# One split tile less on TensorE, more of the low parts on VectorE, and the fourth store moved

**Trace summary.** The page is one execution under the profiler, slowest core; times in us unless marked ns, Lnnn a source line. Parts: engine busy times, 40 slices in busy tenths (PEclk is TensorE's granted clock), DMA queues, the critical chain, the costliest instruction groups (busy, mean ns, idle before and its releaser), DMA issues.

```text
span 773.4 us, 7945 instructions
## 1 busy us (share of the span) xinstructions
PE 731.3 (95%) x2542; PEld 456.6 (59%) x2542; DVE 675.1 (87%) x515; ACT 399.6 (52%) x570; POOL 576.2 (75%) x452
## 2 busy tenths in 40 slices
PE   0796899999999999999999999999999999999997
PEld 0343466566666666566666666566666666666755
DVE  1226799999999999999999999999999999999794
ACT  1014445656545655656555556556545566555563
POOL 6776678888778887888778887888778877544342
PEclk9999999999999999999999999999999999999999
DMA  4578799989878777788778787888877877875500
GB/s 124 135 182 192 175 215 205 216 207 214 193 168 192 183 186 182 185 214 213 175 165 195 186 193 171 206 212 193 176 176 191 193 182 180 212 203 123 130 1 1
DMA packets 101838, 136.21 MB, mean 176 GB/s; under 512 B 73147, under 2 KB 79726, under 8 KB 89860
## 3 DMA queue, kind: packets, MB, share of 16 engines
q1 hardware_dynamic: 91252, 131.75, 70.2%
q0 software_dynamic: 10240, 2.64, 3.7%
q10 hardware_dynamic: 304, 1.31, 0.7%
HBM read 127.46 MB, written 8.20 MB: 175 GB/s over the span
## 4 chain that ended last, share of the span: by engine, by line
PE 82%; POOL 6%; DMA 4%; DVE 3%; issue 3%; ACT 1%; SPq 0%; DVEq 0%; POOLq 0%
PE cur L545 16%; PE cur L554 13%; PE cur L555 13%; PE cur L525 13%; PE cur L528 10%; PE cur L561 7%; PE cur L535 6%; POOL emb L184 6%; DMA near<-x_dram 3%; PE mlp_ps L582 2%; DVE zr L468 2%; PE mlp_ps L590 1%; DVE zs L463 0%; DVE z L455 0%; DVE z_lo L476 0%
## 5 line engine op out<-in xcount | busy, mean ns | idle before, releaser
L184 POOL DMA_INDIRECT emb<-table,ids_sb x320 | 305.1, 953 | 84.5 <-issue 68.8
L193 POOL TENSOR_TENSOR z_plo<-zr,z_hi 128x1024 fp32r<-128x1024 f32 (+1 forms) x128 | 270.9, 2117 | 101.7 <-ACT z_hi L328 64.0
L323 ACT ACTIVATE z_hi<-zs 128x1024 fp32r<-128x1024 f32 x128 | 131.6, 1028 | 227.8 <-DVE zs L463 227.8
L554 PE MATMUL cur<-z_hi,w_hi 128*128 128x512 f32 x480 | 241.0, 502 | 0.0
L468 DVE TENSOR_TENSOR zr<-feat_rep,factor 128x1536 f32<-128x1536 f32 x128 | 223.3, 1745 | 0.0
L555 PE MATMUL cur<-z_hi,w_lo 128*128 128x512 f32 x480 | 190.0, 396 | 0.0
L476 DVE TENSOR_TENSOR z_lo<-zs,z_hi 128x1024 fp32r<-128x1024 f32 x128 | 155.3, 1213 | 11.3 <-PE cur L561 11.3
L463 DVE TENSOR_TENSOR zs<-feat_rep,factor 128x1024 f32<-128x1024 f32 x128 | 156.3, 1221 | 9.6 <-ACT factor L348 6.0
L545 PE MATMUL cur<-zr,w_sb 128*128 128x512 f32 x320 | 159.5, 596 | 4.4 <-DVE zr L468 4.1
L328 ACT ACTIVATE z_hi<-zr 128x1024 fp32r<-128x1024 f32 (+1 forms) x128 | 121.5, 949 | 40.1 <-DVE zr L468 35.7
L525 PE MATMUL cur<-z,w_sb 117*128 117x512 f32 x256 | 117.7, 603 | 7.5 <-DVE z L449 7.5
(11 more groups left out here) (51 smaller groups left out, 348.3 us busy)
## 6 DMA issues: line engine op xcount, KB each, us to landing
feat_rep<-x_dram SPq DMA_DIRECT2D x32, 1280.0 KB, 8.5
hid_rep<-h_dram SPq DMA_DIRECT2D x31, 1024.0 KB, 12.8
near<-x_dram SPq DMA_DIRECT2D x32, 936.0 KB
own<-x_dram SPq DMA_DIRECT2D x32, 234.0 KB
hop<-x_dram SPq DMA_DIRECT2D x32, 234.0 KB
emb<-table,ids_sb POOLq DMA_INDIRECT x320
h_dram<-act SPq DMA_DIRECT2D x30, 128.0 KB, 4.2
x_dram<-emb SPq DMA_DIRECT2D x32, 80.0 KB
```

The costliest lines, as they stand in the source:

```text
L184: nc.gpsimd.indirect_dma_start(emb[q][:, g, :], None, table, bass.IndirectOffsetOnAxis(ids_sb[:, k:k + 1], 0)).then_inc(gathered[q], 16)
L193: nc.gpsimd.tensor_tensor(z_plo[k % PLO_BUFS][:, 0:POOL_LO[t], :], zr[n % ZR_BUFS][:, 0:POOL_LO[t], :], z_hi[n % HI_BUFS][:, DVE_LO[t]:SPL ...
L323: nc.scalar.activation(z_hi[n % HI_BUFS][:, 0:DVE_LO[t], :], zs[:, 0:DVE_LO[t], :], ACT.Copy).then_inc(hi_made, 1)
L554: nc.tensor.matmul(cur1[:], w1_hi[:, S_AT[t] + s, :], z_hi[n % HI_BUFS][:, s, :], start=False, stop=False)
```

**Starting point.**

| | value |
|---|---|
| profiled execution | 775.23 us, span 773.4 us |
| mean granted clock of TensorE | 0.996 |
| PE busy | 731.3 us (95%) |
| VectorE busy | 675.1 us (87%) |
| GpSimd busy | 576.2 us (75%) |
| ScalarE busy | 399.6 us (52%) |
| DMA | 136.21 MB, mean 176 GB/s |
| plain layer-1 matmuls (L545) | x320 |
| split layer-1 matmuls by z_hi (L554, L555) | x480 each |
| VectorE zs, 128x1024 (L463) | x128, mean 1221 ns |
| VectorE zr, 128x1536 (L468) | x128, mean 1745 ns |
| VectorE z_lo, 128x1024 (L476) | x128, mean 1213 ns |
| GpSimd z_plo (L193) | x128, mean 2117 ns |

**Reference program.**

```python
e = stack([tbl_f[ids[:, f]] for f in range(39)])             # (1024, 39, 16)
z0 = einsum('bid,bjd->bdij', e, e).reshape(B, D, 39 * 39)
cur0 = relu(einsum('bdk,kl->bld', z0, W0))                    # L = 128
next_h, direct0 = split(cur0, 2, axis=1)                      # 64 each
z1 = einsum('bid,bjd->bdij', e, next_h).reshape(B, D, 39 * 64)
cur1 = relu(einsum('bdk,kl->bld', z1, W1))
z = sum(concatenate([direct0, cur1], axis=1), axis=-1)        # (1024, 192)
h = relu(concatenate([z, dense_ctx], 1) @ W_top1 + b_top1)    # 208 -> 512
h = relu(h @ W_top2 + b_top2)                                 # 512 -> 256
y = h @ W_top3                                                # 256 -> 1
```

**Patch.** DVE_LO goes from (2, 2, 2, 2) to (2, 2, 2, 3) and POOL_LO from (2, 2, 2, 1) to (2, 2, 1, 0), so a unit has 14 split tiles and 6 plain ones in place of 15 and 5. The fourth group has no GpSimd part; ScalarE's relu of layer 1 waits for lo_used in place of plo_used. GpSimd gathers four whole units (40 gathers, before 46) ahead of its first z_plo. The store of unit 3 moves from before the loads of unit 2 to the start of the loop. The zs tile in PSUM has three banks in place of two, and the last row of the MLP is put in the third.

```diff
-DVE_LO = (2, 2, 2, 2)
-POOL_LO = (2, 2, 2, 1)
+DVE_LO = (2, 2, 2, 3)
+POOL_LO = (2, 2, 1, 0)
...
-FIRST_GATHERS, POOL_GATHERS = 46, (2, 3, 3, 4)
+FIRST_UNITS, POOL_GATHERS = 4, (2, 3, 3, 4)
...
-        y_ps = cur0[0:1, 0:RS]
+        y_ps = zs[0:1, 2, 0:RS]
...
-            for k in range(FIRST_GATHERS):
+            for k in range(FIRST_UNITS * FG):
                 gather(k)
-            k = FIRST_GATHERS
+            k = FIRST_UNITS * FG
...
             store_x(2)
-            store_x(3)
             load_pair(2)
             load_hidden(1)
             load_feat(1)
             for u in range(UNITS):
-                if 0 < u and u + 3 < UNITS:
+                if u + 3 < UNITS:
                     store_x(u + 3)
...
             def relu1(u):
-                act.wait_ge(plo_used, NPOOLED * (u + 1))
+                act.wait_ge(lo_used, TJ * (u + 1))
...
                 round_hi(u, 3)
-                round_phi(u, 3)
...
                     for s in range(DVE_LO[t]):
-                        last = nc.tensor.matmul(cur1[:], w1_hi[:, S_AT[t] + s, :], z_lo[n % LO_BUFS][:, s, :], start=False, stop=False)
+                        last = nc.tensor.matmul(cur1[:], w1_hi[:, S_AT[t] + s, :], z_lo[n % LO_BUFS][:, s, :], start=False,
+                                                stop=t == TJ - 1 and s == DVE_LO[t] - 1)
                     last.then_inc(lo_used, 1)
-                    if t == TJ - 1:
-                        pool_lo(u, t)
```

More of the change, by code:

```diff
@@ L534, in pool_lo @@
                 for s in range(POOL_LO[t]):
-                    last = nc.tensor.matmul(cur1[:], w1_hi[:, S_AT[t] + DVE_LO[t] + s, :], z_plo[k % PLO_BUFS][:, s, :], start=False, stop=t == TJ - 1 and s == POOL_LO[t] - 1)
+                    last = nc.tensor.matmul(cur1[:], w1_hi[:, S_AT[t] + DVE_LO[t] + s, :], z_plo[k % PLO_BUFS][:, s, :], start=False, stop=False)
                 last.then_inc(plo_used, 1)
```

**Effect.** The kernel now needs 0.92% more time.

The kernel takes 782.73 us (median of 15, 777.96 to 784.05) against 775.23 us before (15 runs, 771.22 to 778.13): a ratio of 1.0092, interval 1.0077 to 1.0107, so it is slower by 0.9%, about 7 us. The forecast was 775.6 us in 771 to 780. The profiled execution took 783.08 us, span 781.2 us, against a span of 773.4: 7.8 us to explain.

What follows compares the result with a forecast made beforehand. The prediction took TensorE to bound the steady stretch and summed +5.2 us (TensorE's plain tile) + 0.6 (VectorE, last two units) - 5.4 (start) to near zero: 775.6 us, range 771 to 780.

Steps and rivals of the forecast that it cites:

- what bounds the kernel: Steady stretch, 400 to 700 us: TensorE sets the pace, busy 300 of 300 us, VectorE 287 with short waits.
- the price of the tile: Layer 1 on TensorE: plain tile 0.86 us, split tile 0.70; one tile turned plain costs 0.16 us a unit.
- the count of units: TensorE's 0.16 us a unit was charged for all 32 units, +5.2 us on the path.
- VectorE's extra 0.53 us a unit: VectorE: zs and z_lo of the fourth group one tile longer, zr one shorter; fits in about 0.9 us idle a unit.
- The 0.6 us set aside for the last two units: Last two units, where VectorE leads: its longer operations may add some 0.6 us.
- GpSimd's lost work pays nothing: GpSimd loses more than 2 us of z_plo work a unit; PE hardly waits for it, so no gain.
- That takes back about 5 us: Start, unit 2: near load without unit 3's store ahead ends VectorE's 5.36 us wait; about 5 us gained, at most 6.5.
- the gain itself: Start of the kernel: the earlier near load of unit 2 was entered in the sum as -5.4 us.
- 7 us sooner: Start, sync queue: without unit 3's store ahead, the near load of unit 2 can go some 7 us sooner.
- The way to a slower kernel: Start: the earlier load can crowd the first hid_rep load, making 779 us; slower by over 0.5% had chance 0.24.

**Why the prediction was wrong.**

The forecast was 775.6 us, a price of 5.2 us for TensorE and 0.6 for VectorE against a gain of 5.4 at the start; the kernel took 782.73 us. The main cause of the slowdown is two costs of like size. TensorE, which is full in the steady stretch (300 of 300 us), pays 0.15 to 0.16 us a unit (32 of the 1024 samples) for one more plain tile: 3.9 us over the last 25 of the 32 units, of the 7.8 us between the traces. And the start, where the store of unit 3 was moved and 40 gathers in place of 46 came first, was forecast as a gain of 5.4 us and was a loss of 4.2 us by unit 6 (units are counted from 0).

With the tile change alone the kernel took 776.88 us, a ratio of 1.0047 to the kernel before; with the start change alone 780.87 us, a ratio of 1.0092, as large as that of the whole change. The two do not add up: in the traces the start costs 5.4 us where it was changed alone, with TensorE waiting for GpSimd's z_plo, and 4.2 us in the whole change, where GpSimd has fewer of them to make.

**Right: what bounds the kernel, and the price of the tile.** The forecast had 0.86 us for a plain tile against 0.70 for a split one, 0.16 us a unit, and the units drifted by 0.15 to 0.16. With VectorE's extra tile kept but the tile left split on TensorE, the drift was gone and the kernel took 773.56 us, 0.9989 of the time before. The Trainium skill, FP8 and Floating Point Precision, section TensorE Precision Notes, says that true FP32 takes 4 passes through the array. If all passes took the same time, an estimate from that page puts a plain tile at 4/3 = 1.33 times a split one of three passes; the trace has 0.86 to 0.70 us, 1.23 times, in two records for a plain tile and not four.

**Slightly off: the count of units.** The sum took 32 units, 5.2 us. The first six wait for DMA and not for TensorE, and absorb theirs: with the tiles alone unit 6 was 0.65 us late and unit 31 4.59. Between the traces of before and after the term is 3.9 us.

**Right: VectorE's extra 0.53 us a unit fits in its idle time.** With its extra tile alone it was busy 294.65 of 300 us, for 287.17 before, at no cost in time. The 0.6 us set aside for the last two units did not come; the distance to the kernel before shrank there by 0.4 us.

**Right in the steady stretch only: GpSimd's lost work pays nothing.** GpSimd's busy time fell from 576.2 to 498.0 us and TensorE stayed full. But behind the changed start it counts: with the start change alone, seven z_plo tiles a unit in place of five, TensorE waited 1.04 us at 184.85 for the last of them, and the lag grew from 3.9 us at unit 6 to 5.4 at unit 9.

**Wrong: "That takes back about 5 us".** This is the step that failed: the near load of unit 2 (near is the layout that VectorE's first product of a unit reads) was to go sooner with the store of unit 3 no longer ahead of it, and about 5 us would be won. The step read one wait, VectorE's 5.36 us for near of unit 2, and counted its end as a gain for good. The wait did vanish: that product began at 67.51 in place of 71.35 us. But what was moved had to go somewhere. The store of unit 3 came to stand behind 2304 KB of loads (hid_rep and feat_rep) on the same queue, its three small stores took 13.64 us to issue in place of 1.68, the near load that depends on it was issued 4.9 us later than before, and VectorE waited 7.76 us for it in place of 4.60. At unit 3 the whole gain was gone. With that store put ahead of the big loads the issue took 4.15 us and near of unit 3 was taken at 84.03 in place of 88.88 us (778.64 us in all). The Trainium skill, DMA: Bandwidth & Descriptors, section Queues, rings and completion order, says that each DMA engine takes up the descriptors of a ring in ring order, though a later one may finish its write before an earlier one. The trace fits that order: feat_rep, issued at 60.17, landed at about 77.9 us, and the store issued behind it, of which the small parts are 42 KB, was all there at 79.34.

**Missing: the gathers.** The forecast did not price 40 gathers in place of 46. GpSimd runs in program order, so after gather 40 it stood idle 7.75 us for its first z_plo, where it had issued six more gathers before, and it stayed six behind. The last gather of unit 5 went at 110.71 in place of 98.96 and landed at 115.9 us, where the store of unit 5 had gone at 106.72 before; the near load of unit 5 was bunched with the loads of feat_rep and hid_rep, took 16.44 us, and VectorE waited 5.39 us in place of 1.00. With 46 gathers put back that wait was gone, and unit 6 began 5.2 us sooner (779.13 us in all).

**Oversized: the gain itself.** With 46 gathers and the store of unit 3 put right behind the loads of unit 2, ahead of the big loads, the kernel took 775.11 us, a ratio of 1.0026, against 1.0047 for the tiles alone. The intervals overlap; the traces put the gain at 3.1 us, where 5.4 was forecast. There is one near buffer, so the load of unit 3 needs the products of unit 2 done, and that load still took 14.7 us (72.62 to 87.28) and left a 5.02 us wait. Nor did the first load go 7 us sooner: it went 2.7 us sooner, as it waits for unit 2's own store, which took 7.84 us to land.

**The way to a slower kernel** that the forecast stated was crowding of the first hid_rep load, and 779 us. The direction came true, the mechanism did not: VectorE's first layer-1 product began at 58.45 against 57.47 us, no later than the 1.0 us by which that execution was late from unit 0 on.

What stays open: how much of that 1.0 us is chance. Unit 0 started from 0.7 us early to 2.9 us late over the seven other traces set against the kernel before, 1.8 us late with the start change alone and 0.7 early with VectorE's tile alone, which both share the loads and the work up to there with the kernel before; part of it is absorbed at the next DMA wait. And single spans and timed ratios differ by up to some 2 us for the same kernel, so the split of the start's loss between store and gathers is known by the waits, not to a tenth by the time.

**What to carry to other kernels.**

When a queued transfer is moved later to free the one behind it, look at what it will stand behind, and follow its own consumers for the next two or three units: a vanished wait is a gain only when the next wait of the same kind does not grow. On an engine that issues gathers and computes in program order, work issued ahead of the first blocking wait is a reserve; count it in units of the consumer before cutting it. And where one engine is full, a price per tile read from the spacing of its starts holds to a few hundredths of a microsecond, but only in the units in which that engine is the one waited for.

**What was not expected of the hardware.**

Issuing a DMA is not a fixed cost to the queue. The same three small stores of unit 3 (42 KB) took 1.68 us to issue where the queue had issued no load for 19 us, 4.15 and 5.90 us in the two kernels where they came right behind the loads of unit 2 (1404 KB), and 13.64, 13.34 and 14.16 us in the three where the loads of hid_rep and feat_rep (2304 KB) stood between. The runs do not tell whether bytes, the number of rows or one of the two loads sets this. All later transfers of that queue, wanted or not, stand behind this.
